# Both ends of a fused image-tokens, mixer and soft-expert kernel: the opening in pieces, the last weights in halves

## The chip, the cores and the metric
One core of a Trainium2 chip runs the whole kernel. The metric is device time in microseconds. The core has TensorE (matrix products; its weight loads are listed apart as PEld), VectorE (DVE in the rows), ScalarE (ACT), GpSimd (POOL) and SyncE (SP), which here only issues DMAs. SP, ScalarE and GpSimd each issue DMAs from a queue of their own (SPq, ACTq).

## What is computed
```python
h = tokens(x)                      # 16x16 patches, stride 8, of 8 images 3x224x224: 27*27 patches -> 192, + b, cls, pos
h = concatenate([h, txt], axis=1)  # 730 + 128 = 858 rows of 192 for each of the 8 batches
h = h + attn(layernorm(h))         # a = xW1+b1, g = silu(xW2+b2), 4-tap causal conv of a, silu, (a*g)Wf + bf
y = ffn(layernorm(h))              # soft mixture of 64 experts
# ffn: xn = l2norm(x); logits = xn . (scale * l2norm(phi))
#      d = softmax over tokens, c = softmax over experts
#      xs = d^T xn;  hh = gelu(xs w1[n] + b1[n]);  ys = hh w2[n] + b2[n];  y = c ys
out = h + y
```
The state-space part of the mixer does not enter the output and is not computed. The experts' weights are 64 pairs of 192x768 and 768x192, 75 MB in fp32, and make most of what is read.

## The kernel before
Everything is written out by hand: five engine programs with semaphores, no scheduler. All data are fp32 (the mixer's input product splits each operand in a high and a low part, XH/XL and W0H/W0L/WRS).

**Opening.** SP issues the patch filter (Wt), the image of batch 0 in one DMA (X), the positions (PB, three pieces), the token bias and the class token (XN2), the text (H, batch 0 and then the other seven), the mixer's weights W0 and WR, then the constants (CHAN, BF, Wf, PHI, SC, b1T), the next image and the first four expert units. One semaphore, in_pos, counts all from PB to the text; in_const counts weights and constants together. ScalarE's x_order brings the image's three channels into the order that TensorE reads (XD). TensorE's embed (L457) makes six tiles of 122 tokens in three pairs: for each tile 3 channels times 2 row blocks accumulate. VectorE's keep_embed adds the positions (L912), count1 takes the statistics of each tile, scale1 aggregates, ScalarE's root1_ takes the root, shift1 the reciprocal and shift, norm1_ writes XN (L749), GpSimd's twice copies half of it, turn1 transposes on TensorE, keep_high and keep_low move the result out in two parts. TensorE then waits for all of it, for the rounded weights (W0H, W0L, WRS), for the phi work (phi_ready) and for ident2, and starts mixer_in (L494). On VectorE a chain of small operations makes FIX and CB2 from CHAN (the fix chain, L1067 to L1075), followed by the phi chain (L1080 to L1086).

**Batches.** In each of 8 batches TensorE runs mixer_in for three blocks of 128 channels with and without gate, then the embedding of the next batch, then mixer_out; the softmaxes of the batch before lie between. ScalarE's tap3 and VectorE's conv do the convolution, GpSimd's gate the product, add_bf (L399) adds the output bias to H, x_order on ScalarE and GpSimd orders the next but one image.

**Experts.** 64 units of 1152 KB, each one matrix of two experts, pass through 14 slots of STAGE. SP loads unit k when w_spent says that unit k - 14 has been used. Eight groups of eight experts: first(g) (L665), turn(g), VectorE's bias, gelu(g), second(g) (L688), the copy YS by ScalarE's keep_y (L886), and send: eight small DMAs (L283) that place each expert's rows in YB. The last group's are sent by SP and ScalarE, four each. Then VectorE adds the expert bias b2e to YB in four pieces (L1199), TensorE makes the output products (L712), VectorE adds them to H (L1203) and SP and ScalarE store the even and the odd batches, four DMAs each batch (L297 to L301). The order of the last adds, LAST, interleaves two batches.

## Time and profile before

| | |
|---|---|
| median of 3 runs | 568.22 us (566.52 to 570.11) |
| profiled execution | 567.98 us |
| its span in the trace | 565.9 us |
| TensorE busy | 466.2 us, 82% |
| VectorE / ScalarE / GpSimd busy | 50% / 38% / 28% |
| read / written in HBM | 88.46 / 5.27 MB |

### The profile page before, as it was taken

The page shows a single profiled execution, that of the slowest core. Times are in us where ns is not written, and L with a number is a line of the kernel's source. Part 1 is how long each engine was busy: PE and PEld are TensorE (multiplying, and loading weights), DVE is VectorE, ACT ScalarE, POOL GpSimd, SP SyncE. Part 2 cuts the span into 40 slices and gives each one's busy share as a digit, 9 for nine tenths or more (in the row PEclk, how much of TensorE's full clock was granted, in tenths as well). Part 3 has the DMA queues.
Part 4 walks back from the last instruction along what each step waited for, and adds up shares of the span by engine and source line. Part 5 has one row for each costly group of instructions (what it writes and reads, how often), then busy time and mean ns, then how long its engine had stood idle before and what let it go on. Part 6 is the DMA issues. An engine that isn't in the chain of part 4 may idle for free.

```text
span 565.9 us, 7743 instructions
## 1 busy us (share of the span) xinstructions
PE 466.2 (82%) x3000; PEld 363.1 (64%) x3000; DVE 280.8 (50%) x753; ACT 217.2 (38%) x352; POOL 157.0 (28%) x174
## 2 busy tenths in 40 slices
PE   0928999999999999999999998779767686576671
PEld 0927988999999999989989987634212122121261
DVE  0365579577696695785795787342010001000063
ACT  4154458367566564674573582213000001000100
POOL 7051444225225324513532231002033031130300
PEclk9967999999999999999999997559787778977987
DMA  6871020020110200200000277219999999999438
GB/s 211 280 284 59 1 83 1 1 83 2 30 53 2 84 1 0 83 2 1 0 2 1 89 304 295 93 56 362 409 399 418 406 402 420 401 411 395 187 117 258
DMA packets 22382, 94.63 MB, mean 167 GB/s; under 512 B 4047, under 2 KB 7696, under 8 KB 17226
## 3 DMA queue, kind: packets, MB, share of 16 engines
q1 hardware_dynamic: 19346, 91.12, 41.9%
q10 hardware_dynamic: 1208, 2.66, 1.4%
q0 software_dynamic: 1792, 0.36, 0.3%
q8 instruction: 23, 0.38, 0.3%
q14 instruction: 13, 0.11, 0.1%
HBM read 88.46 MB, written 5.27 MB: 166 GB/s over the span
## 4 chain that ended last, share of the span: by engine, by line
PE 56%; DMA 20%; DVE 13%; ACT 4%; SPq 3%; issue 1%; ACTq 0%; DVEq 0%
DMA STAGE<-in_ew 19%; PE PS L457 17%; PE PS L494 10%; PE PS L507 8%; PE PS L665 3%; PE PS L688 3%; PE PS L534 2%; PE PS L533 2%; DVE CV L953 2%; DVE H L1203 2%; PE PS L552 2%; SPq L262 2%; DVE XN L987 2%; PE PS L563 1%; DMA X<-in_xp 1%
## 5 line engine op out<-in xcount | busy, mean ns | idle before, releaser
L457 PE MATMUL PS<-Wt,XD 128*122 128x192 f32 x576 | 100.0, 333 | 13.5 <-ACT XD L730 13.5
L457 PEld LDWEIGHTS PS<-Wt,XD 128*122 128x122 f32 x576 | 95.5, 189 | 14.2 <-issue 13.5
L688 PE MATMUL PS<-STAGE,HG 128*32 128x384 f32 x384 | 63.1, 644 | 32.0 <-DMA STAGE<-in_ew 30.9
L953 DVE SCALAR_TENSOR_TENSOR CV<-PS,CHAN,CV 128x857 f32<-128x857 f32 (+2 forms) x72 | 79.8, 1108 | 10.7 <-ACT CV L766 8.7
L405 POOL TENSOR_TENSOR AG<-AG,CV 128x732 f32<-128x732 f32 x24 | 50.9, 2119 | 109.2 <-ACT CV L777 109.2
L283 POOL DMA_DIRECT2D YB<-YS x56 | 30.0, 544 | 134.4 <-ACT YS L886 134.4
L688 PEld LDWEIGHTS PS<-STAGE,HG 128*32 128x32 f32 x384 | 17.3, 140 | 74.3 <-DMA STAGE<-in_ew 46.0
L507 PE MATMUL PS<-Wf,AG 128*122 128x192 f32 (+1 forms) x336 | 60.5, 334 | 0.0
L665 PE MATMUL PS<-STAGE,XPD 128*32 128x384 f32 x384 | 47.4, 568 | 13.5 <-DMA STAGE<-in_ew 12.3
L507 PEld LDWEIGHTS PS<-Wf,AG 128*122 128x122 f32 (+1 forms) x336 | 55.9, 191 | 0.1
L1162 DVE TENSOR_TENSOR HB<-PS,b1T 128x64 f32<-128x64 f32 x48 | 7.1, 218 | 79.7 <-PE PS L675 79.7
L494 PE MATMUL PS<-XH,W0H 128*128 128x512 f32 x96 | 37.5, 390 | 7.2 <-DVE PHN L1086 6.4
L665 PEld LDWEIGHTS PS<-STAGE,XPD 128*32 128x32 f32 x384 | 14.4, 125 | 41.9 <-issue 20.7
L886 ACT ACTIVATE YS<-PS 128x384 f32<-128x384 f32 x8 | 3.9, 491 | 86.8 <-PE PS L688 86.8
L415 POOL COPY XD<-X 128x762 f32<-128x762 f32 x14 | 21.9, 1592 | 53.6 <-PE PS L457 53.6
L494 PE MATMUL PS<-XH,W0L 128*128 128x512 f32 x96 | 35.0, 365 | 0.0
L494 PE MATMUL PS<-XH,WRS 128*128 128x512 f32 x96 | 35.0, 364 | 0.0
L494 PE MATMUL PS<-XL,W0H 128*128 128x512 f32 x96 | 34.9, 363 | 0.0
L494 PE MATMUL PS<-XL,WRS 128*128 128x512 f32 x96 | 34.6, 363 | 0.0
L1152 DVE COPY HS<-PS 128x384 f32<-128x384 f32 x8 | 4.5, 558 | 52.8 <-PE PS L665 52.8
L777 ACT ACTIVATE CV<-CV,CB 128x858 f32<-128x858 f32 x24 | 24.3, 1011 | 13.4 <-DVE CV L956 13.1
L766 ACT ACTIVATE CV<-PS,CHAN 128x858 f32<-128x858 f32 x24 | 23.4, 977 | 9.4 <-PE PS L494 9.2
(126 smaller groups left out, 784.2 us busy)
## 6 DMA issues: line engine op xcount, KB each, us to landing
STAGE<-in_ew SPq DMA_DIRECT2D x64, 1152.0 KB, 22.3
X<-in_xp SPq DMA_DIRECT2D x8, 1134.0 KB, 5.1
out<-H SPq DMA_DIRECT2D x4, 504.0 KB
out<-H ACTq DMA_DIRECT2D x4, 504.0 KB
YB<-YS POOLq DMA_DIRECT2D x56, 6.0 KB, 5.2
H<-in_txt SPq DMA_DIRECT2D x1, 672.0 KB
Wt<-in_wt SPq DMA_DIRECT2D x1, 576.0 KB, 3.8
PB<-in_pos SPq DMA_DIRECT2D x1, 544.5 KB
```

Of the source, the lines that this page charges most:

```text
L262: sp.dma_start(STAGE[:, s, :], ew1[e0:e0 + 2, :, :].rearrange("e (q c) h -> (e q) (c h)", c=3)).then_inc(staged[s], 16)
L283: eng.dma_start(YB[n:n + EXP + 1:EXP, :, :], YS[TILE * p + B * k:TILE * p + B * k + B, g % 2, k * D:(k + 1) * D]).then_inc(sent, 16)
L405: nc.gpsimd.tensor_tensor(img, img, tiles_of(CV[:, c, :]), ALU.mult).then_inc(ag_ready, 1)
L415: nc.gpsimd.tensor_copy(XD[:, c, :, :], src).then_inc(xd_ready, 1)
L457: mm = nc.tensor.matmul(bank(E_BANK[q])[0:ROWS, k * D:(k + 1) * D], XD[:, c, j, a:a + ROWS], Wt[:, c, r, :], start=(c + r == 0), stop=(c + ...
L494: mm = nc.tensor.matmul(bank(first + n)[:, 0:hi - lo], w[:, cols], x[:, s, lo:hi], start=(part == 0 and k == 0), stop=(part == 1 and k == 1))
L507: mm = nc.tensor.matmul(bank(O_BANK[q])[0:rows, k * D:(k + 1) * D], AG[:, c, tile_cols(t)], Wf[:, c, :], start=(c == 0), stop=(c == CT - 1))
L665: mm = nc.tensor.matmul(bank(H_BANK + n)[TILE * p:TILE * p + TILE, 0:HID], XPD[:, g % 2, p, c, :], STAGE[:, (u + p) % SLOTS, at:at + HID], ...
L688: mm = nc.tensor.matmul(bank(Y_BANK + g % 2)[TILE * p:TILE * p + TILE, 0:2 * D], HG[:, j, 2 * B * p:2 * B * p + TILE], w, start=(j == 0), ...
L766: nc.scalar.activation(CV[:, c, :], wide(U_BANK[c]), ACT.Identity, scale=CHAN[:, c, TAPS - 1:TAPS]).then_inc(last_tap, 1)
L777: nc.scalar.activation(CV[:, c, :], CV[:, c, :], ACT.Silu, bias=CB2[:, c, :]).then_inc(c_silu, 1)
L953: nc.vector.scalar_tensor_tensor(out=cv[:, d:SEQ], in0=wide(U_BANK[c])[:, 0:SEQ - d], scalar=CHAN[:, c, k:k + 1], in1=cv[:, d:SEQ], op0=AL ...
```

## The change
- **Image.** Batch 0's image comes in two DMAs (the first third, for channel 0, and the rest), the patch filter in two from ScalarE's queue, which also takes over the token bias and CHAN. Channel 0 is ordered by ScalarE, 1 by VectorE, 2 by GpSimd. GpSimd's clearing of H is split: batch 0 ahead of its copy, the other seven behind.
- **First tiles.** TensorE runs tiles 0 to 3 of batch 0 channel by channel into four banks, waiting for each channel alone; tiles 4 and 5 follow as before.
- **First norm.** Statistics, root, shift and norm of batch 0 go in two parts: tiles 0 to 3, then 4 to 6, with the evictions between them. A table for the root is loaded ahead of the first use.
- **Semaphores and order of loads.** Weights (in_w), text of batch 0 (in_txt0) and of the others (in_txt) get counters of their own. The mixer's weights go ahead of the text; the text of batches 1 to 7 goes behind the constants.
- **Phi.** The root of phi and its three VectorE operations move to batch 0 (after ScalarE's second table load, after VectorE's keep_out(0, 3)). A copy is left out of the fix chain.
- **Experts.** turn(g + 1) goes ahead of second(g). The last unit comes in two halves by rows of w2; the last second runs pairs 0 and 1, then pairs 2 and 3, and waits for the second half from its fourth step. VectorE's keep_last takes the result out in two halves and adds the expert bias B2L there (eight small loads by GpSimd); the other 56 experts' bias is added to YB ahead of that in two operations. b2e is loaded four units earlier.
- **Last sends and outputs.** The two queues take pairs 0, 2 and 1, 3. TensorE runs 14 products without use, then waits for the sends alone. The adds go batch by batch.

```diff
-        LAST = [(b + k, 2 * q, min(2, TILES - 2 * q)) for b in range(0, B, 2) for q in range(4) for k in range(2)]
+        LAST = [(b, 2 * q, min(2, TILES - 2 * q)) for b in range(B) for q in range(4)]
...
-                sp.dma_start(Wt[:, :, :, :], wt).then_inc(in_wt, 16)
-                load_x(0)
+                x0 = xp[0, :, :, :].rearrange("p c n -> p (c n)")
+                sp.dma_start(X[:, 1:RUN * SPAN], x0[:, 0:RUN * SPAN - 1]).then_inc(in_x0[0], 16)
+                sp.dma_start(X[:, RUN * SPAN:1 + CH * BLOCKS], x0[:, RUN * SPAN - 1:CH * BLOCKS]).then_inc(in_x0[1], 16)
...
-                for k in range(SLOTS, EXP):
+                for k in range(SLOTS, EXP - 1):
...
+                sp.wait_ge(w_spent, EXP - SLOTS)
+                load_w2_part(sp, (EXP - 1) % SLOTS, EXP - 2, range(0, KJ // 2))
+                load_w2_part(sp, (EXP - 1) % SLOTS, EXP - 2, range(KJ // 2, KJ))
...
+                for c in range(CH):
+                    pe.wait_ge(xd0[c], 1)
+                    if c < 2:
+                        pe.wait_ge(in_wt[c], 16)
+                    for t in range(FIRST):
+                        for r in range(2):
+                            a, j = divmod(r * GRID + t, RUN)
+                            mm = nc.tensor.matmul(bank(FIRST_BANK[t])[0:ROWS, 0:D], XD[:, c, j, a:a + ROWS], Wt[:, c, r, :],
+                                                  start=(c + r == 0), stop=(c + r == CH))
+                        if c == CH - 1 and t % 2:
+                            mm.then_inc(emb_done, 1)
...
                 pe.wait_ge(w0_ready, 1)
                 pe.wait_ge(wr_ready, 1)
-                pe.wait_ge(phi_ready, 1)
-                pe.wait_ge(mask_ready, 4)
-                pe.wait_ge(two_ready, 1)
...
                 for g in range(NG - 1):
+                    turn(g + 1)
                     second(g)
-                    turn(g + 1)
...
+                for _ in range(14):
+                    nc.tensor.matmul(bank(0)[:, 0:P], ident[:, :], ident[:, :], start=True, stop=True)
+                pe.wait_ge(yb_ready, 2)
+                pe.wait_ge(last_sent, GROUP * 16)
...
                 act.wait_ge(eps_ready, 1)
-                root1_(0)
-                norm1_(0)
-                for q in range(4):
-                    keep_high(0, q)
+                root1_(0, slice(0, FIRST), first_root)
+                norm1_(0, range(FIRST))
+                keep_high(0, 0)
+                keep_high(0, 1)
+                root1_(0, slice(FIRST, TILES))
+                norm1_(0, range(FIRST, TILES))
+                keep_high(0, 2)
+                keep_high(0, 3)
                 x_order(1)
-                act.wait_ge(phi_len, 1)
-                nc.scalar.activation(pn[:, :], pn[:, :], ACT.Sqrt).then_inc(phi_root, 1)
...
+                def keep_last(half):
+
+                    rows, g = slice(half * EXP, (half + 1) * EXP), NG - 1
+                    dve.wait_ge(w_spent, spent(g, 1) - PAIRS // 2 * (1 - half))
+                    dve.wait_ge(in_b2l, GROUP * 16)
+                    wait(dve, ys_sent[g % 2], g // 2 * GROUP * 16)
+                    nc.vector.tensor_tensor(YS[rows, g % 2, :].rearrange("p (k d) -> p k d", k=2), bank(Y_BANK + g % 2)[rows, 0:2 * D].rearrange("p (k d) -> p k d", k=2),
+                                            B2L[rows, :].unsqueeze(1).broadcast_to([EXP, 2, D]), ALU.add).then_inc(ys_ready, 1)
...
+                dve.wait_ge(ys_sent[0], NG // 2 * GROUP * 16)
+                dve.wait_ge(ys_sent[1], (NG // 2 - 1) * GROUP * 16)
+                for h in range(2):
+                    r = slice(h * EXP, h * EXP + EXP - GROUP)
+                    nc.vector.tensor_tensor(YB[r, :, :], YB[r, :, :], b2e[r, :].unsqueeze(1).broadcast_to([EXP - GROUP, B // 2, D]), ALU.add).then_inc(yb_ready, 1)
+                keep_last(0)
+                keep_last(1)
```

## Rows read from the trace of the kernel before

**Rows 1.** The page: GB/s moved in 40 equal slices of the span.
```profile
GB/s 211 280 284 59 1 83 1 1 83 2 30 53 2 84 1 0 83 2 1 0 2 1 89 304 295 93 56 362 409 399 418 406 402 420 401 411 395 187 117 258
```

**Rows 2.** The chain of waits, to 100 us: start us, us, what.
```profile
1.21 6.34 DMA X<-in_xp
...
8.93 4.43 ACT XD L730 x3
...
13.49 14.44 PE PS L457 x72
...
44.47 14.18 PE PS L494 x60
...
83.54 2.12 DVE XN L987 x7
```

**Rows 3.** The timeline near the end: start us, us, engine, line, operation.
```profile
526.29 4.27 POOL L283 DMA_DIRECT2D YB<-YS  x8 [19.21 <-ACT YS L886]
...
531.57 4.06 PE L688 MATMUL PS<-STAGE,HG 128*32 128x384 f32 x42 [2.37 <-DMA STAGE<-in_ew]
...
542.78 1.02 DVE L1203 TENSOR_TENSOR H<-PS,H 128x384 f32<-128x384 f32 x2 [0.93 <-PE PS L712]
...
545.58 0.36 SPq L297 DMA_DIRECT2D out<-H  x1
```

**Rows 4.** The chain of waits at the end.
```profile
538.77 1.79 DMA YB<-YS
...
541.10 2.98 PE PS L712 x16
```

**Rows 5.** Windows at the end: engine busy (count), granted clock, DMA share, GB/s.
```profile
541.00:546.00 5.00, 4.90 (x42) 4.90 (x44) 3.81 (x11) 0.00 (x0) 0.00 (x0) 0.68 0.00 0
546.00:551.00 5.00, 4.58 (x48) 3.52 (x44) 5.00 (x14) 0.00 (x0) 0.00 (x0) 1.00 0.90 268
```

**Rows 6.** The same windows in the opening, TensorE first.
```profile
13.00:18.00 5.00, 4.51 (x14) 4.54 (x15) 0.23 (x1) 0.34 (x1) 0.00 (x0) 1.00 1.02 287
18.00:23.00 5.00, 5.00 (x30) 5.00 (x30) 2.00 (x4) 0.00 (x0) 0.00 (x0) 1.00 0.73 162
```

**Rows 7.** The timeline of the opening.
```profile
1.60 7.77 POOL L385 MEMSET H<- 32x9216 f32 x1
...
3.58 6.97 SPq L313 DMA_DIRECT2D XN<-in_cls  x1
...
14.48 1.10 SPq L310 DMA_DIRECT2D AG<-in_w  x2
...
17.77 0.36 DVE L1037 TENSOR_TENSOR PB<-PB,XN 122x192 f32<-122x192 f32 x1 [17.77 <-DMA H<-in_txt]
...
31.82 0.96 DVE L1057 TENSOR_TENSOR W0L<-W,W0H 128x768 fp32r<-128x768 f32 x1
31.92 3.17 ACT L749 ACTIVATE XN<-H,SMALL 128x192 f32<-128x192 f32 x7 [0.47 <-DVE SMALL L933]
...
36.00 0.61 ACT L757 ACTIVATE XH<-PS 128x488 fp32r<-128x488 f32 x1 [0.91 <-PE PS L470]
...
43.11 0.55 DVE L1082 RECIPROCAL pr<-pn 96x64 f32<-96x64 f32 x1 [0.32 <-ACT pn L823]
```

**Rows 8.** GpSimd's last small DMA of L283 (530.02), its time to landing.
```profile
DMA to landing us min/median/max: 2.7/2.7/2.8
```

**Rows 9.** Single lines, durations ns min/median/max, first and last start.
```profile
L421 POOL COPY XN<-XN x1: 875/875/875, 33.0 to 33.0; 128x128 f32<-128x128 f32 x1
...
L421 POOL COPY XN<-XN x4: 236/293/294, 74.7 to 76.9; 128x128 f32<-128x128 f32 x3, 128x64 f32<-128x64 f32 x1
...
L1067 DVE TENSOR_TENSOR XS<-CHAN x1: 2167/2167/2167, 39.3 to 39.3; 128x3 f32<-128x3 f32 x1
...
L399 POOL TENSOR_TENSOR H<-H,BF x8: 3039/3044/3052, 38.4 to 317.7; 128x1344 f32<-128x1344 f32 x8
```

More of the change, by code:

```diff
@@ L384, in _, with twice @@
                 pool.wait_ge(id_ready, 2)
-                nc.gpsimd.memset(H[96:P, :, 0:RUN, :], 0.0).then_inc(zeroed, 1)
+                nc.gpsimd.memset(H[96:P, 0, 0:RUN, :], 0.0).then_inc(zeroed, 1)
                 pool.wait_ge(zeroed, 1)
+                pool.wait_ge(in_x0[1], 16)
+                nc.gpsimd.tensor_copy(XD[:, 2, :, :], X[:, 2 * BLOCKS:2 * BLOCKS + RUN * SPAN].rearrange("p (i j) -> p j i", j=RUN)).then_inc(xd0[2], 1)
+                pool.wait_ge(xd0[2], 1)
+                nc.gpsimd.memset(H[96:P, 1:B, 0:RUN, :], 0.0).then_inc(zeroed, 1)
+                pool.wait_ge(zeroed, 2)
+                def twice(b):
+                    for q in range(4):
+                        t = slice(2 * q, min(2 * q + 2, TILES))
+                        pool.wait_ge(norm1, b * TILES + t.stop)
+                        nc.gpsimd.tensor_copy(XN[:, t, D:2 * P], XN[:, t, P:D]).then_inc(xn_twice, 1)
+                twice(0)
+                pool.wait_ge(xn_twice, 4)
                 nc.gpsimd.memset(X2T[HALF:HALF + 1, :, :, :], 0.0).then_inc(mask_ready, 1)
@@ L438, in _ @@
                 nc.gpsimd.memset(XPD[:, :, :, :, :], 0.0).then_inc(xpd_zero, 1)
+                pool.wait_ge(ce_ready, B)
+                nc.gpsimd.memset(B2L[:, :], 0.0).then_inc(b2l_zero, 1)
+                pool.wait_ge(b2l_zero, 1)
+                for k in range(GROUP):
+                    at = TILE * (k // 2) + B * (k % 2)
+                    pool.dma_start(B2L[at:at + B, :], eb2[EXP - GROUP + k:EXP - GROUP + k + 1, :].broadcast_to([B, D])).then_inc(in_b2l, 16)
                 for g in range(NG - 1):
@@ L735, in keep_cls, with root1_ @@
                     nc.scalar.activation(H[0:1, b, 0, :], PB[0:1, 0, :], ACT.Identity).then_inc(cls_done, 1)
-                def root1_(b):
-                    act.wait_ge(mean1, (b + 1) * TILES)
-                    nc.scalar.activation(rs1[:, :], mv1[:, :, 1], ACT.Sqrt, bias=eps).then_inc(root1, 1)
+                def root1_(b, tiles=slice(0, TILES), done=root1):
+                    act.wait_ge(mean1, b * TILES + tiles.stop)
+                    nc.scalar.activation(rs1[:, tiles], mv1[:, tiles, 1], ACT.Sqrt, bias=eps).then_inc(done, 1)
                 def root2_(s):
@@ L911, in keep_embed @@
                     dve.wait_ge(emb_done, b * 3 + q + 1)
-                    nc.vector.tensor_tensor(H[0:ROWS, b, 2 * q:2 * q + 2, :], pair(E_BANK[q], ROWS), PB[0:ROWS, 2 * q:2 * q + 2, :], ALU.add).then_inc(emb_used, 1)
+                    src = pair(E_BANK[q], ROWS)
+                    if b == 0 and q < 2:
+                        src = PS[0:ROWS, FIRST_BANK[2 * q]:FIRST_BANK[2 * q] + 2, 0:D]
+                    nc.vector.tensor_tensor(H[0:ROWS, b, 2 * q:2 * q + 2, :], src, PB[0:ROWS, 2 * q:2 * q + 2, :], ALU.add).then_inc(emb_used, 1)
                 def keep_cls(b):
@@ L921, in count1, with scale1, shift1 @@
                         nc.vector.bn_stats(st1[:, t, :], H[:, b, t, :]).then_inc(stats1, 1)
-                def scale1(b):
-                    dve.wait_ge(stats1, (b + 1) * TILES)
+                def scale1(b, tiles=range(TILES)):
+                    dve.wait_ge(stats1, b * TILES + tiles.stop)
                     wait(dve, norm1, b * TILES)
-                    for t in range(TILES):
+                    for t in tiles:
                         nc.vector.bn_aggr(mv1[:, t, :], st1[:, t, :]).then_inc(mean1, 1)
-                def shift1(b):
-                    dve.wait_ge(root1, b + 1)
-                    nc.vector.reciprocal(rs1[:, :], rs1[:, :]).then_inc(rstd1, 1)
-                    dve.wait_ge(rstd1, b * 2 + 1)
-                    nc.vector.scalar_tensor_tensor(out=nm1[:, :], in0=mv1[:, :, 0], scalar=-1.0, in1=rs1[:, :], op0=ALU.mult, op1=ALU.mult).then_inc(rstd1, 1)
+                def shift1(b, tiles=slice(0, TILES), rooted=root1, done=rstd1):
+                    dve.wait_ge(rooted, b + 1)
+                    nc.vector.reciprocal(rs1[:, tiles], rs1[:, tiles]).then_inc(done, 1)
+                    dve.wait_ge(done, b * 2 + 1)
+                    nc.vector.scalar_tensor_tensor(out=nm1[:, tiles], in0=mv1[:, tiles, 0], scalar=-1.0, in1=rs1[:, tiles], op0=ALU.mult, op1=ALU.mult).then_inc(done, 1)
                 def keep_low(b, q):
```

209 lines of the change are left out of this document (119 added, 90 removed).

## The prediction

> **What bounds the kernel now.** I read the page first, for the shape of the span. The bandwidth row [rows 1] has three parts: an opening of 44 us with little going on, batches in which TensorE is busy and the DMA almost idle, and from about 382 us a stretch at 400 to 420 GB/s that is the expert weights streaming in. Then I read the chain of waits over the first 60 us and around the end, the timelines beside it, and the granted clock.
>
> The opening is a single file of steps [rows 2]. The image lands at 7.55 us, ScalarE orders its three channels one after another (4.43 us), TensorE starts at 13.49 and embeds for 14.44 us; then come statistics, root, norms, transposes, and at last the small fix and phi work on VectorE, and only at 44.47 us does the first mixer product start. From there TensorE is on the chain through all batches, so what the opening saves is handed on. It is handed on through the expert part too: the weight stream begins when the first expert product gives slots back, and it runs at its own rate whatever the time it starts.
>
> The end is again a single file [rows 3, 4]: the last weights let TensorE run 4.06 us from 531.57, ScalarE copies, eight small DMAs go out, the last lands at 540.56, a bias add, products from 541.10, 32 adds, stores from 545.58 to the end. While the stores run the DMA engines are 90% busy at 268 GB/s [rows 5], so the stores are bound by transfer, and the end moves with the first store.
>
> **Opening, step by step.** Times are on the clock of the profiled execution.
>
> - Image and patch filter. The bytes are the same, only split over two queues. By the landing of 7.55 us for all of it, the first third of the image with the filter beside it should be down at about 4.8. ScalarE should have its four DMA issues and the table load behind it by then. One channel takes it 4.43/3 = 1.5 us, so channel 0 is ready at 6.3. Channels 1 and 2 go to VectorE and GpSimd at 7.6; I bound each by 1 to 3 us, since no row of before has them side by side, and take 9.2 for the later one.
> - TensorE. In its first window 14 records took 4.51 us, 0.32 each; in the next 30 took 5.00, 0.167 each [rows 6]. The granted clock prints as 1.00 in both, so I go by the durations: half speed for 4.5 us, then full. Channel 0 of four tiles is 16 records: 14 at 0.32 and 2 at 0.167, from 6.4 to 11.2. Channels 1 and 2 need 16 x 0.167 = 2.7 each, to 13.9 and 16.6, and both copies are long done. The last two tiles (24 records, 4.0 us) end at 20.6, against 27.93: 7.3 us earlier.
> - Positions. VectorE could not add them before 17.77, because one semaphore counted the large text load too [rows 7]. That load moves behind the constants. But SP's issue of the class token stalled 6.97 us, to 10.55, and it stays where it is, so the positions land no sooner than about 12.5. The adds are over by 14.2, before the first pair of tiles (15.2). Hidden, with 1 us of cover.
> - Mixer weights. In before the last pair was issued at 14.48 [rows 7], behind the text. Now it goes out around 13.5. A landing takes between 2.7 us for a small one [rows 8] and 6.34 with the queue full [rows 2]; I take 4.5, 18.0. ScalarE rounds them, twice 768 columns, some 0.85 each where VectorE takes 0.96 for as many [rows 7], to 19.7 and takes the first root at 20.0; VectorE's statistics of four tiles are ready at 18.2, so the weights, not the embedding, are what is late here, by 1.5 us.
> - First norm, first part. VectorE's reciprocal and shift end at 20.4, four norms at 3.17/7 = 0.45 each [rows 7] end at 22.2, GpSimd's copies and the transposes follow inside that, and two evictions of 0.61 end at 23.6.
> - Second part. VectorE has the last two tiles, the text tile and the aggregates done by 23.5 (the constants land at about 21). Second root 23.9, shift 24.5, three norms to 26.0, transposes to 26.7, evictions to 27.4. The mixer starts at 27.5. Every one of these steps crosses two engines, and I add 0.5 us for waits not counted: 28.0 against 44.47, **-16.5**. Bounds: 26.5 if the weights land when the embedding is ready; 32.5 if queue or copies cost 4.5 us more.
> - Fix and phi. The phi chain (reciprocal 0.55 [rows 7] and the two small operations after it, 1.16 us with their gaps) leaves the path at the start and is put at the end of batch 0 on VectorE, ahead of the statistics and norms of batch 0's output. Those are on the chain of waits ([rows 2], the row of 83.54), so I count them in full: **+1.1** (0 to 1.2).
> - The fix chain stays ahead of the first tap. The mixer used to wait for it; now it has 4 us of the first mixer product as cover, and ScalarE's copy of the next image 1.6 us of that. It is worth nothing in itself, but what GpSimd does meanwhile matters. In before its first add, of three columns, took 2.167 us, and it ended with GpSimd's addition of 3.04 us; a GpSimd copy took 875 ns beside a two-input VectorE operation and 293 ns elsewhere [rows 9]. So these two hold each other up. By my times VectorE reaches the fix at about 28.6, just when GpSimd, after four small memsets, begins two copies of 1.5 us and then the 3.04 us addition. If only a copy or two comes between, the fix ends at about 32, and the tap it gates is due at 32.0: 0 to 1 us. If the addition comes between as well it ends at 35.5, 3.5 late, with little slack. I take **+1.0** (0 to 4).
>
> The Trainium skill (SBUF — State Buffer, section Who interferes with whom) states this as a lock: a VectorE instruction with two SBUF inputs and a GpSimd one that reads SBUF exclude each other for a whole instruction, while a GpSimd instruction that only writes doesn't count. By it the memset moved behind the image copy (7/8 of the 7.77 us of [rows 7], 9.2 to 16.0) would cost the position adds nothing; if it did hold them, they would be over at 17.5 and the mixer would start some 2 us later. The trace agrees on the first half [rows 9] and has no case of the second.
>
> **Middle.** The transposes of the next group move ahead of the second product. In the stream TensorE waits for weights, so 1 us of transposes is hidden; slots come back later by 1.6 us only in the first group, with some eight loads queued ahead of them. Biases of the last group cost GpSimd eight small issues while it would wait anyway. Zero (-0.5 to +1.5).
>
> **End, step by step.**
> - Last product. The transposes being done, group 7's activations are ready at 526.5, not 527.6. Four column groups make one step of 0.32 us, twelve steps in 4.06 us; two of them alone should take the same steps, so pairs 0 and 1 run 526.6 to 530.5, pairs 2 and 3 take 1.9 us for the first half (down by then) and 1.9 for the second, to 534.3, against 535.64.
> - VectorE is the next one late. It must wait for group 6's last small DMA, issued at 530.02 with 2.7 us to land [rows 3, 8], so it starts the bias adds at 532.8; two of 768 columns cost 0.96 each, as W0L's 768 columns did [rows 7]; then two copies, each 0.51 like an output add of that size (1.02 for two): 535.2 and 535.7. In before the sends began at 536.18. Of the 1.3 us above 0.5 is left.
> - Sends. ScalarE's four issues, from 536.18, had the last one's start at 538.77, and the landing behind the last issue's start 1.79 [rows 4]. From 535.2 the last starts at 537.8 and lands at 539.5. TensorE starts then, not after another add: 539.6 against 541.10, **-1.5**.
> - Clock. First outputs came 1.68 us after the start, at the low clock (0.68 granted over 541 to 546, [rows 5]). The 14 filler products (3 us) shorten the idle time from 5.5 to 2.3 us; if the clock holds it is 0.85: **-0.8** (0 to -0.8).
> - Order. The first store now needs three adds of one batch, not five of two interleaved ones: TensorE gives a pair each 0.65 us, so it goes at 542.3 and the old one went at 545.58: another **-1.0**. A batch is then added in 1.7 us and stored in some 2.3, so the stores stay the bound.
> Sum of the end: -3.3 (-0.5 to -5).
>
> Sum: -16.5 + 1.1 + 1.0 + 0 - 3.3 = -17.7. The profiled execution took 567.98 (span 565.9, 2.1 around it), 0.24 under the median of 568.22, so 567.98 - 17.7 = 550.3; on the median 550.5.
>
> **Rivals.**
> 1. The lock decides: the fix chain waits for copies and addition, TensorE stalls 3 us in batch 0 and the conv chain with it, 2 to 4 more than I took: 553.5. For it: both rows of [rows 9], and the near coincidence of times. Against: 1 us either way separates them. (The Trainium skill's rule above, if it holds in full, gives this time.)
> 2. The opening is bound by arrivals: positions, weights or constants land 4 to 6 us after my times, since the issues wait in SP's queue. Mixer at 33, 555. For it: the 6.97 us stall [rows 7]. Against: the first slice of the span moved 211 GB/s and the next two 280 [rows 1], so there is room.
> 3. The end gives nothing: VectorE's adds and the split sends eat the half-load's gain, fillers run at the low clock (6 us, to 540.3) and hold the products: 553.5.
> 4. Slower: TensorE has scattered work before the mixer, with gaps at 20.6 and 23.6, and stays at half speed in batch 0 (in before it rose 4.5 us after 44.47). At half speed a record takes twice the time [rows 6], so each us of work costs one more. From 18 us of low work on, beyond the 4.5 of before, the loss exceeds the gain; batch 0's 14.18 us of mixer and its embedding of some 12 would give 576. Against: after TensorE's start in before the records were short 4.5 us later [rows 6].
> 5. It doesn't do what it says: the work moved out of the opening comes back in batch 0 since VectorE and ScalarE are the bound there: 562 or so. Against: TensorE is busy 14.18 us without a break from 44.47.
>
> **Numbers.** Forecast (546 to 552.5) 0.50; rival 1 0.15; rival 2 0.15; rival 3 0.06; better than 546 0.06; rival 5 0.05; rival 4 0.03. The range of eight in ten is 546 to 557.5. A measurement of this kernel tells about 1% from no change; faster by over 1% is under 562.5: 0.93; same 0.04; slower 0.03.
>
> **What would show it.** Right: the first product at about 6.5 us; embedding over at 20 to 21; first mixer product at 27 to 29; batch 1's norm to tap chain 1.1 us longer; the stream as before in length; TensorE's last expert product over 2.8 us after the last load; first store some 3 us nearer to it. Wrong: a fix operation of VectorE longer than 1 us with TensorE idle behind it; a late load under VectorE's or ScalarE's first wait; output stores with pauses.

## The result, and the profile after

The changed kernel took 558.22 us (median of four, 557.74 to 559.11) against 568.2 (566.52 to 570.11) for the kernel before: ratio 0.9825 [0.9801, 0.9849]. It is faster by 10 us. I had forecast 550.5 and a range of 546 to 557.5; the time lies 0.7 above the range. The forecast for the sign held; the size did not. The profiled execution took 558.24, with a span of 556.4 (before: 567.98 and 565.9). Of all runs below one is far off: one of the four with 25 fillers took 693.16 us at a granted clock of 0.64 in place of 0.92, and its time and ratio are given without it.

The page of the kernel after, GB/s in 40 slices, answers to [rows 1]: the opening is three slices, then the batches start.

```profile
GB/s 203 287 358 2 84 1 0 85 2 1 83 2 2 83 1 1 84 1 1 2 0 2 220 300 246 85 31 410 408 403 406 418 400 420 401 400 406 185 128 255
```

The chain of waits of the kernel after, first 60 us (start us, us, what), answers to [rows 2]:

```profile
3.18 12.38 DMA XN<-in_cls
...
31.08 1.49 DVE XS L1142
32.59 3.02 DVE XS L1142
36.25 0.98 ACT CV L819
...
39.82 7.69 PE PS L522 x30
47.51 11.71 PE PS L485 x72
```

The image and ScalarE's ordering of it are gone from the head of the chain; the class token's DMA stands there. Three tiny adds of the fix (XS, L1142) are on it, and TensorE comes back only at 39.82. The timeline of the same kernel (start us, us, engine, line, operation, and in brackets the idle time before with its releaser) shows why:

```profile
15.58 0.36 DVE L1107 TENSOR_TENSOR PB<-PB,XN 122x192 f32<-122x192 f32 x1 [6.54 <-DMA XN<-in_cls]
...
28.95 0.77 PE L522 MATMUL PS<-XH,W0H 128*128 128x512 f32 x1 [0.61 <-ACT XH L813]
...
29.42 3.11 POOL L443 COPY XD<-X 128x762 f32<-128x762 f32 x2
29.49 1.56 DVE L1142 TENSOR_TENSOR XS<-CHAN 128x3 f32<-128x3 f32 x1
...
32.49 3.09 POOL L427 TENSOR_TENSOR H<-H,BF 128x1344 f32<-128x1344 f32 x1
32.59 3.01 DVE L1142 TENSOR_TENSOR XS<-XS,CHAN 128x3 f32<-128x3 f32 x1
...
36.25 0.98 ACT L819 ACTIVATE CV<-PS,CHAN 128x858 f32<-128x858 f32 x1 [5.93 <-DVE CB L1149]
...
39.82 0.57 PE L522 MATMUL PS<-XH,W0H 128*128 128x512 f32 x1 [2.79 <-ACT AG L826]
```

What to see: the first mixer product is at 28.95 (before 44.47), but the first tap, of ScalarE at 36.25, was released by the fix after 5.93 us in which ScalarE did nothing. The fix's three adds of three columns each took 1.56, 1.48 and 3.01 us and ended with the GpSimd operation that ran at that moment. TensorE later stood still for 2.79 us.

The end of the kernel after, timeline, answers to [rows 3, 4]:

```profile
516.82 0.49 ACT L950 ACTIVATE YS<-PS 128x384 f32<-128x384 f32 x1 [10.63 <-PE PS L733]
...
517.60 4.28 POOL L294 DMA_DIRECT2D YB<-YS  x8 [21.14 <-ACT YS L950]
...
524.29 1.94 DVE L1288 TENSOR_TENSOR YB<-YB,b2e 56x768 f32<-56x768 f32 x2 [16.38 <-issue]
525.08 3.39 PE L751 MATMUL PS<-ident 128*128 128x128 f32 x28
526.25 1.14 DVE L1249 TENSOR_TENSOR YS<-PS,B2L 64x384 f32<-64x384 f32 x2
526.83 2.29 SPq L294 DMA_DIRECT2D YB<-YS  x4
526.84 3.31 ACTq L294 DMA_DIRECT2D YB<-YS  x4
531.38 4.22 PE L762 MATMUL PS<-YB,CTt 64*128 64x192 f32 x28 [2.90 <-DMA YB<-YS]
...
535.86 0.36 SPq L303 DMA_DIRECT2D out<-H  x1
```

The windows of the kernel after (busy us and count of TensorE, its weight loads, VectorE, ScalarE, GpSimd; granted clock; DMA share; GB/s) answer to [rows 5]:

```profile
39.80:43.50 3.70, 3.68 (x11) 3.23 (x12) 3.59 (x5) 1.85 (x2) 1.51 (x1) 0.54 0.04 17
525.50:528.50 3.00, 2.97 (x27) 2.78 (x25) 1.83 (x3) 0.00 (x0) 0.00 (x0) 1.00 0.01 3
531.40:535.30 3.90, 3.90 (x28) 3.90 (x28) 1.14 (x3) 0.00 (x0) 0.00 (x0) 0.56 0.00 0
536.00:541.00 5.00, 3.33 (x38) 3.04 (x40) 4.91 (x12) 0.00 (x0) 0.00 (x0) 1.00 0.84 257
```

The granted clock is near one half in two places where it matters: behind the stall of 2.79 us, and at the first output products. (It is also 0.50 for the first 4.25 us of the mixer; the kernel before had some 4.5 us of that too.) It was full during the fillers, and 2.90 us after they had ended the products still began at it: it was 0.74 from 531.38 to 531.90 and 0.50 from there to 535.00.

**Where the 9.5 us of span come from.** The same event in both traces, and how much earlier it is:

```
event                                      before   after    shift   step
first mixer product                         44.47   28.95   -15.52   opening      -15.5
embedding of batch 1 starts                 58.66   47.51   -11.15   fix and lock  +4.4
last norms of batch 0's output, first       83.54   73.47   -10.07   phi           +1.1
first expert product                       376.19  366.71    -9.48   batches       +0.6
ScalarE's copy of group 6 (YS)             525.51  516.82    -8.69   stream        +0.8
first output product                       541.10  531.38    -9.72   last product  -1.0
first store                                545.58  535.86    -9.72   clock, order   0
end of the span                            565.9   556.4     -9.5    stores        +0.2
```

### The profile page after: what moved, and what is told of

The parts are those of the page before. It is cut to its first block, busy times and chain, and to the rows that moved or that the text cites. A ratio compares the mean times of both kernels' runs of the same rounds, so it can differ in the third digit from the quotient of the medians.

```text
span 556.4 us, 7818 instructions
## 1 busy us (share of the span) xinstructions
PE 467.4 (84%) x3028; PEld 367.6 (66%) x3028; DVE 287.7 (52%) x755; ACT 212.3 (38%) x350; POOL 163.7 (29%) x185
## 4 chain that ended last, share of the span: by engine, by line
PE 53%; DMA 20%; DVE 13%; ACT 4%; issue 4%; SPq 3%; ACTq 0%; POOL 0%; DVEq 0%
DMA STAGE<-in_ew 17%; PE PS L485 15%; PE PS L522 9%; PE PS L535 9%; PE PS L707 4%; PE PS L565 3%; PE PS L564 2%; DVE CV L1020 2%; DMA XN<-in_cls 2%; PE PS L583 2%; DVE XN L1054 2%; PE PS L762 2%; PE PS L733 2%; SPq L268 1%; PE PS L596 1%
## 5 line engine op out<-in xcount | busy, mean ns | idle before, releaser
L485 PE MATMUL PS<-Wt,XD 128*122 128x192 f32 x528 | 89.6, 328 | 0.0
L485 PEld LDWEIGHTS PS<-Wt,XD 128*122 128x122 f32 x528 | 85.2, 185 | 0.7
L707 PE MATMUL PS<-STAGE,XPD 128*32 128x384 f32 x384 | 58.4, 636 | 27.8 <-DMA STAGE<-in_ew 26.7
L733 PE MATMUL PS<-STAGE,HG 128*32 128x384 f32 x384 | 48.9, 529 | 15.1 <-DMA STAGE<-in_ew 14.0
L707 PEld LDWEIGHTS PS<-STAGE,XPD 128*32 128x32 f32 x384 | 16.6, 138 | 65.4 <-DMA STAGE<-in_ew 38.3
L733 PEld LDWEIGHTS PS<-STAGE,HG 128*32 128x32 f32 x384 | 15.5, 116 | 44.4 <-DMA STAGE<-in_ew 22.4
L945 ACT ACTIVATE HS<-PS 128x384 f32<-128x384 f32 x8 | 3.9, 492 | 72.2 <-PE PS L707 72.2
L830 ACT ACTIVATE CV<-CV,CB 128x858 f32<-128x858 f32 x24 | 24.3, 1012 | 14.1 <-DVE CV L1023 13.7
```

Source lines behind the costliest of these rows:

```text
L485: mm = nc.tensor.matmul(bank(E_BANK[q])[0:ROWS, k * D:(k + 1) * D], XD[:, c, j, a:a + ROWS], Wt[:, c, r, :], start=(c + r == 0), stop=(c + ...
L707: mm = nc.tensor.matmul(bank(H_BANK + n)[TILE * p:TILE * p + TILE, 0:HID], XPD[:, g % 2, p, c, :], STAGE[:, (u + p) % SLOTS, at:at + HID], ...
L733: mm = nc.tensor.matmul(bank(Y_BANK + g % 2)[TILE * p:TILE * p + TILE, 0:2 * D], HG[:, j, 2 * B * p:2 * B * p + TILE], w, start=(j == 0), ...
L830: nc.scalar.activation(CV[:, c, :], CV[:, c, :], ACT.Silu, bias=CB2[:, c, :]).then_inc(c_silu, 1)
```

## The experiments

Each time is a median with its ratio to the kernel before, run on the same chip beside it (567.88 to 568.65 in these sets); the edits are against the changed kernel, and `...` marks lines left out. Stretches within a kernel are from its one trace.

**GpSimd's copies held back.** If the fix chain is slow only because of what GpSimd does beside it, then holding GpSimd until the chain is done should give back the whole stall.

```diff
                 pool.wait_ge(mask_ready, 4)
+                pool.wait_ge(fix_ready, 1)
                 x_order(1)
```

> The changed kernel, with one wait more: GpSimd begins its copies of the next image and the output bias only when the fix chain is done (fix_ready). Theory of the shared port: in the changed kernel the three small adds of the fix chain took 1.56, 1.5 and 3.0 us because each stood behind one GpSimd instruction (copy, copy, addition); with GpSimd held back each takes 0.17 us, the fix is done at about 30.7 us, the first tap starts at 33 us when its product is ready, TensorE's wait of 2.8 us ahead of the second gate product goes, and so does the half-speed stretch behind it: 4.4 us in all, about 553.8. Rival: the adds are slow by themselves or wait for something else than GpSimd (a load, ScalarE): they stay long and the time stays at 558.

553.12 us, ratio 0.9735 [0.9695, 0.9776], span 549.4. The timeline of this kernel at the fix:

```profile
29.02 0.77 PE L523 MATMUL PS<-XH,W0H 128*128 128x512 f32 x1 [0.61 <-ACT XH L814]
...
29.56 0.15 DVE L1143 TENSOR_TENSOR XS<-CHAN 128x3 f32<-128x3 f32 x1
...
30.85 3.09 POOL L443 COPY XD<-X 128x762 f32<-128x762 f32 x2 [1.42 <-DVE CB L1150]
...
33.03 0.98 ACT L820 ACTIVATE CV<-PS,CHAN 128x858 f32<-128x858 f32 x1 [2.67 <-PE PS L523]
```

The same adds take 0.15 us, and the first tap waits for the product again, not for the fix. The mixer of batch 0 runs 14.41 us in one piece from 29.02, where the changed kernel needed 18.56 from its start to the next embedding. One wait more on an engine that nobody waits for here is worth 5.1 us by the medians; 4.1 of that can be seen at batch 1's embedding (43.44 against 47.51).

**The fix chain earlier.** The other way to have the chain alone: in VectorE's idle time ahead of the positions, with its constants counted by a semaphore of their own.

```diff
+                dve.wait_ge(in_chan, 16)
+                for k in range(1, TAPS):
...
+                nc.vector.tensor_tensor(CB2[:, :, :], CB2[:, :, :], CHAN[:, :, TAPS:TAPS + 1], ALU.add).then_inc(fix_ready, 1)
                 dve.wait_ge(in_pos, N_POS)
...
-                for k in range(1, TAPS):
...
-                nc.vector.tensor_tensor(CB2[:, :, :], CB2[:, :, :], CHAN[:, :, TAPS:TAPS + 1], ALU.add).then_inc(fix_ready, 1)
```

> The changed kernel with the whole fix chain moved to VectorE's idle time behind its image copy (9 to 15 us), CHAN on a counter of its own. GpSimd then runs a copy until 10.4 us and a memset of 6.8 us after it. Theory of the shared port with memsets exempt: the first add waits at most for the end of the copy, 1.4 us, the others take 0.17 us beside the memset, fix done before 13 us, and the time falls by the same 4.4 us as with the extra wait, to about 553.8. If memsets lock as well, one add takes until 17.3 us, position adds come 1.7 us later and the gain is some 2.5 us, 555.7. Rival (fix operations slow by themselves): they take over 1 us each here too, but hidden, so the time still falls while the rows show long adds.

553.44 us, 0.9738 [0.9703, 0.9772], span 552.2. The lines from the loop to the sum into CB2 are the ones that move. Its timeline:

```profile
10.38 6.81 POOL L404 MEMSET H<- 32x8064 f32 x1
11.34 0.17 DVE L1110 TENSOR_TENSOR XS<-CHAN 128x3 f32<-128x3 f32 x1 [2.43 <-DMA CHAN<-in_chan]
...
29.52 3.12 POOL L443 COPY XD<-X 128x762 f32<-128x762 f32 x2
29.58 1.61 DVE L1152 TENSOR_TENSOR ident<-ident 128x64 f32<-128x64 f32 x1
```

The adds take 0.17 us in the middle of GpSimd's memset, which only writes. Of what was left behind, one operation with two inputs (L1152) met the copies and took 1.61, with nobody waiting for it: batch 0's mixer ran 13.90 us unbroken from 29.05, and batch 1's embedding began at 42.95 against 47.51 in the kernel after.

**The class token's wait.** The text bias ahead of it goes to 127 partitions, and the SP issue behind it took 7.96 us. Only 122 rows of a tile are used, so 121 rows are enough.

```diff
-place(XN2[1:P, 1, :], tb.unsqueeze(0).broadcast_to([P - 1, D]))
+place(XN2[1:ROWS, 1, :], tb.unsqueeze(0).broadcast_to([ROWS - 1, D]))
```

> The changed kernel; the token bias goes to rows 1 to 121 of the position correction instead of 1 to 127 (rows 122 to 127 are never read). Theory: 127 rows have no divisor up to 16 but 1, so this load and the class token behind it run on one DMA engine, which holds SP's queue for 7.96 us and lands at 15.55 us; 121 rows spread over 11 engines, the issue takes 0.4 us, the positions land by 9 us, the mixer weights about 6 us sooner, and what is late next is the first four tiles of TensorE (16 to 17.5 us). First mixer product 1 to 1.5 us earlier than 28.95, 557. Rival: the queue is full of image bytes and the stall stays with the same landing, no change.

557.1 us, 0.9808 [0.9775, 0.9841], span 554.8. Its timeline:

```profile
3.38 0.33 SPq L321 DMA_DIRECT2D XN<-in_cls  x1
...
9.93 6.81 POOL L404 MEMSET H<- 32x8064 f32 x1
13.36 0.36 DVE L1107 TENSOR_TENSOR PB<-PB,XN 122x192 f32<-122x192 f32 x1 [4.90 <-DMA XN<-in_cls]
...
15.42 1.44 DVE L984 COPY H<-PB 1x192 f32<-1x192 f32 x1
```

The issue fell from 7.96 to 0.33 us, the landing moved by 2.2 us only (15.58 to 13.36), and the first eviction began 2.2 us earlier too (14.82 against 17.04), but the mixer at 27.95, only 1.0 earlier. The rest was lost again: the copy of the class row, 0.25 us in the kernel after, now met the memset and took 1.44. By medians the 1.1 us are not told from nothing; the trace shows them at the mixer's start.

The Trainium skill (DMA: Bandwidth & Descriptors, section Why a DMA increments its semaphore by 16 and not by 1) says that a DMA uses the largest number of engines up to 16 that divides its partitions; its own example is 1 for 127. By that rule the load ahead sits on one engine, and with 121 rows on 11. The change in the issue, 7.96 to 0.33, is in line with it; no run here shows on how many engines either load ran.

**The turn of the next group behind the product,** as it was before, for the 0.8 us that the stream became longer.

```diff
-                    turn(g + 1)
                     second(g)
+                    turn(g + 1)
```

> The changed kernel with the transposes of the next expert group behind the second product again, as before. From the first expert product to the end of group 6 the changed kernel took 150.1 us and the one before 149.2. If the new order delays the slots and so the stream, these 0.9 us come back here, but group 7's last activation is 1 us later again, which was hidden behind the small sends of group 6: about 557.5. Rival: the stream's 0.9 us are scatter of the transfer rate: the stretch stays at 150, and the time is 558.2 or up to 1 us more.

557.88 us, 0.9821 [0.9779, 0.9863], span 556.1: no difference. From the first expert product to ScalarE's copy of group 6 it is 149.3 us before, 150.1 after, and 151.1 here, where the turn stands as before. The other kernels, all with the turn moved, have 149.3 to 150.8. So the 0.8 us are scatter of the stream and not the turn. One row of its end bears on the clock:

```profile
531.68 3.95 PE L762 MATMUL PS<-YB,CTt 64*128 64x192 f32 x28 [2.13 <-DMA YB<-YS]
```

TensorE had been idle for 2.13 us. The clock was 0.76 from 531.60 to 533.60 and 0.54 from there to 536.30: it was still full at the first products and fell among them.

**The old end on the new opening.** Whole last unit, one pass, copies and adds by ScalarE and VectorE as before, interleaved batches, no fillers; only the turn stays.

```diff
-        LAST = [(b, 2 * q, min(2, TILES - 2 * q)) for b in range(B) for q in range(4)]
+        LAST = [(b + k, 2 * q, min(2, TILES - 2 * q)) for b in range(0, B, 2) for q in range(4) for k in range(2)]
...
-for pairs in ((range(PAIRS),) if g < NG - 1 else (range(0, 2), range(2, PAIRS))):
+for pairs in (range(PAIRS),):
...
```

> The changed kernel with the end of the kernel before: last unit in one load, one pass of the last product, result taken out by ScalarE, four sends each, four bias adds on all 64 experts, no filler products, adds of two batches interleaved, biases loaded as before; the transposes stay ahead of the second product. By the account from the two traces the new end is worth 0.9 to 1.1 us, all of it before the output products start: 559.3. By the sum of the prediction it was worth 3.3: 561.5. If the end gives nothing: 558.2.

562.29 us, 0.9875 [0.9848, 0.9902], span 559.7. Its timeline at the end:

```profile
523.58 5.49 PE L720 MATMUL PS<-STAGE,HG 128*32 128x384 f32 x42 [2.03 <-DMA STAGE<-in_ew]
...
534.56 6.74 PE L745 MATMUL PS<-YB,CTt 64*128 64x192 f32 x46 [5.50 <-DVE YB L1271]
```

It is 4.1 us slower than the kernel after by medians, 3.3 by the spans. By the copy of group 6 (517.30 against 516.82) it had lost 0.5 of that: its stretch behind the stall took 8.71 us and not 7.69, and some of it was made good. Its last product then ran at 0.74 of the full clock, 5.49 us for the 42 records that took 4.06 at 1.00 before [rows 3]. From the copy of group 6 to the first output product it has 17.26 us, the kernel before 15.59, the one after 14.56. So the new end is worth 1.0 us against the end as it ran before, and up to 2.7 where the old one meets the low clock. The two-pass form is less exposed to that: with group 6's sends left alone, the eight traces that have it take 14.1 to 14.6 us for this stretch, the three with one pass 15.6 to 17.3.

**The phi chain back in the first norm's shadow.** On top of the early fix, ScalarE's root and VectorE's three operations stand ahead of the first tap and not behind batch 0.

```diff
                 x_order(1)
+                act.wait_ge(phi_len, 1)
+                nc.scalar.activation(pn[:, :], pn[:, :], ACT.Sqrt).then_inc(phi_root, 1)
                 act.wait_ge(fix_ready, 1)
...
```

> The kernel with the early fix chain (553.4) and the phi chain too put back behind the last small operations of the opening, where VectorE now waits for the first tap: VectorE's reciprocal, scale and product and ScalarE's root, ahead of the first tap. Theory: at the end of batch 0 these cost 1.1 us on VectorE's chain; here they are under the first mixer product, so batch 1's norms start 1.1 us sooner and the time is 552.3. Rival: the path through VectorE at the turn of batches 0 and 1 has a parallel path through TensorE, so less than 0.5 comes back.

551.73 us, 0.9706 [0.9678, 0.9734], span 549.8. Its timeline:

```profile
32.28 3.11 POOL L427 TENSOR_TENSOR H<-H,BF 128x1344 f32<-128x1344 f32 x1
32.42 3.12 DVE L1159 TENSOR_TENSOR PHN<-PHI,pr 96x128 f32<-96x128 f32 x1
```

Batch 1's norms come 1.07 us earlier after its embedding (24.89 us, in the kernel after 25.96, before 24.88), as the term of +1.1 had it. But one product of 0.29 us now met GpSimd's addition and took 3.12; the next embedding began 0.43 later than with the fix alone. Each operation with two inputs that is placed there has to be looked at by itself.

**More fillers.** Twenty-five in place of fourteen rounds, so that TensorE is busy until the small DMAs land.

```diff
-for _ in range(14):
+for _ in range(25):
```

> The changed kernel with 25 filler products in place of 14. In the changed kernel they end at 528.5 us, TensorE is idle for 2.9 us, and over 531.4 to 535.3 the granted clock is 0.56: the first store comes 4.48 us after the first output product, as long as in the kernel before. Theory: 25 fillers (6.1 us) end at about 531.2, the clock stays at 1.00, three pairs of output tiles take 0.65 us each in place of 1.25, the first store comes 2.6 us after the first product, and since the stores are bound by transfer the end moves by the same 1.9 us: 556.3. Rival: the stores don't follow, since the later ones are held by the adds: below 0.5 us.

557.76 us (median of three runs), 0.9785 [0.9742, 0.9829], span 555.9. Its timeline:

```profile
532.05 2.54 PE L762 MATMUL PS<-YB,CTt 64*128 64x192 f32 x28 [0.25 <-DMA YB<-YS]
...
534.86 0.36 SPq L303 DMA_DIRECT2D out<-H  x1
```

The first 28 records (14 products) take 2.54 us in place of 4.22, the first store goes 2.8 us after the first product in place of 4.5, but from the first product to the end it is 23.9 in place of 25.0: of the 1.7 us 1.1 are left. The median can't tell that from nothing, and from the first store to the end the fourteen traces scatter from 20.0 to 22.5 us. But with everything else in its place, the clock alone moved the first store by 1.7 us.

**The sends of group 6 on two queues.** SP takes four of GpSimd's last eight.

```diff
-                for g in range(NG - 1):
+                for g in range(NG - 2):
                     send(pool, g, ys_sent[g % 2])
+                send(pool, NG - 2, ys_sent[0], range(0, PAIRS // 2))
...
+                send(sp, NG - 2, half_sent, range(PAIRS // 2, PAIRS))
                 send(sp, NG - 1, last_sent, range(0, 1))
...
```

> The changed kernel; of group 6's eight small sends the last four go out from SP, on a counter of their own, so that GpSimd issues four (2.2 us) in place of eight (4.3 us). Theory: VectorE's bias adds wait for GpSimd's last send to land (524.3 us) and TensorE's last product ends at 525.1; with the sends down at about 522.2 the adds end at 524.1, the second half is taken out right behind the product at 525.7 in place of 527.4, and the output products start 1.7 us sooner: 556.5. Rival: SP's queue still holds the last weights then, and the four sends land later than GpSimd's would have: no gain or a loss.

556.95 us, 0.9791 [0.9765, 0.9817], span 554.4. Its timeline:

```profile
531.17 2.54 PE L764 MATMUL PS<-YB,CTt 64*128 64x192 f32 x28 [2.04 <-DMA YB<-YS]
...
533.98 0.36 SPq L303 DMA_DIRECT2D out<-H  x1
```

The first output product comes 13.71 us after the copy of group 6 and not 14.56: the adds of VectorE had waited for GpSimd's eighth send, and began 6.69 us after the copy in place of 7.47. And with 2.04 us of idle time before the products, not 2.90, the full clock was still granted, with the same 14 fillers. The medians don't tell this kernel from the changed one.

**The interleaved order of the output adds** alone, for the term of -1.0.

```diff
-        LAST = [(b, 2 * q, min(2, TILES - 2 * q)) for b in range(B) for q in range(4)]
+        LAST = [(b + k, 2 * q, min(2, TILES - 2 * q)) for b in range(0, B, 2) for q in range(4) for k in range(2)]
...
```

> The changed kernel with the output adds of two batches interleaved again, all else as changed. The prediction gave the new order 1.0 us. But TensorE makes both batches' tiles pair by pair in either order and in both traces the first store came 4.48 us after the first output product at the low clock. Theory: the third pair of tiles sets the first store, not the number of adds ahead of it, so the order is worth nothing at half speed: 558.2, with the first store 4.4 to 4.7 us after the first product (at full clock up to 0.7 us more than in the new order). By the prediction: 559.2.

557.65 us, 0.9803 [0.9773, 0.9834], span 557.6. The timeline has the first output product at 530.63 and the first store at 535.06, 4.4 us apart as in the kernel after (4.48), at a granted clock of 0.59 from 530.60 to 534.80. Here the adds come in twos:

```profile
531.92 1.02 DVE L1294 TENSOR_TENSOR H<-PS,H 128x384 f32<-128x384 f32 x2 [5.27 <-PE PS L762]
533.20 1.02 DVE L1294 TENSOR_TENSOR H<-PS,H 128x384 f32<-128x384 f32 x2 [0.26 <-PE PS L762]
```

VectorE waits for TensorE ahead of each two. The order is worth nothing at this clock. (The span is longer than the changed kernel's because this trace has 22.5 us from its first store to the end, the most of all; the kernel before and the old end, with the same order, have 20.3.)

**One pass over the last unit,** which also comes in one load again; the rest of the new end is kept.

```diff
-for pairs in ((range(PAIRS),) if g < NG - 1 else (range(0, 2), range(2, PAIRS))):
+for pairs in (range(PAIRS),):
...
```

> The changed kernel with the last unit in one load and the last product in one pass over four pairs. By the traces TensorE's last product ended 2.35 us after the last load's landing in the changed kernel, 4.1 in the one before, and in the kernel with the old end 5.5, there at half speed. Theory: halves are worth 1.7 us of TensorE at least, but VectorE's adds (ready 1.1 us after TensorE in the changed kernel) take 1.1 of it: products start 0.6 us later if the clock is full, 2 us later if the last product runs at half speed: 558.8 to 560.2. Rival: no difference, since the sends are bound by VectorE alone.

559.08 us, 0.9822 [0.9795, 0.9849], span 557.1. Its timeline:

```profile
521.90 6.69 PE L727 MATMUL PS<-STAGE,HG 128*32 128x384 f32 x42 [2.31 <-DMA STAGE<-in_ew]
...
533.18 2.54 PE L756 MATMUL PS<-YB,CTt 64*128 64x192 f32 x28 [1.27 <-DMA YB<-YS]
...
535.99 0.36 SPq L303 DMA_DIRECT2D out<-H  x1
```

The first output product is 17.24 us after the copy of group 6, 2.7 later than with halves; part of that is the clock of the last product, 0.50 from 521.90 to 525.20, where the kernel before had 1.00. And still the end comes only 0.9 later by the medians: here TensorE was idle for just 1.27 us before it, the clock was full, and the first store followed after 2.8 us. The halves' gain and the clock pay for each other; the 0.9 alone is inside the scatter.

**All together.** Early fix, early phi chain with GpSimd held until it is done, 121 rows with the class row copied by ScalarE, split sends; then the same with 20 fillers.

```diff
                 pool.wait_ge(mask_ready, 4)
+                pool.wait_ge(phi_ready, 1)
                 x_order(1)
...
```

> The changed kernel with all that the runs so far point to: fix chain in VectorE's idle time in the opening, phi chain behind it before the first tap and GpSimd held until it is done, token bias on 121 rows, the class token's copy by ScalarE (VectorE's copy stood 1.2 us behind the memset in the run with 121 rows), four of group 6's sends by SP. Sum from the single runs: fix 4.4, phi 1.1, rows 1.0 and copy 0.7, sends 1.7 to 2.5: 9 to 9.7 us under 558.2, 549. Rival: the mixer weights are what is late once the positions are not, so rows and copy bring 1.0 and not 1.7: 549.7.

> The same with 20 filler products in place of 14. The output products start some 13.7 us after group 6's last product; 20 fillers (4.8 us) end about 1.5 us before that, so if the idle time is what lets the clock fall, the first store comes 2.6 us after the first product in each run. With 14 the idle time is some 2.9 us and the clock may or may not hold: this kernel is 0 to 1 us faster than the other. Rival: the stores' end doesn't follow, equal.

548.1 us, 0.9641 [0.9613, 0.9668], span 545.1, and 547.24, 0.9619 [0.9591, 0.9646], span 547.0: two kernels that the times don't tell apart, both some 10 to 11 us under the change and 3.6 to 3.8% under the kernel before. The chain of waits of the first of them, with 14 fillers:

```profile
2.15 10.92 DMA CHAN<-in_chan
...
27.67 13.54 PE PS L525 x60
```

The constants of the channels now stand at the head, the mixer starts at 27.67 and isn't broken. At the end of this kernel's timeline the clock is full after 1.75 us of idle time:

```profile
521.89 2.54 PE L765 MATMUL PS<-YB,CTt 64*128 64x192 f32 x28 [1.75 <-DMA YB<-YS]
...
524.70 0.36 SPq L303 DMA_DIRECT2D out<-H  x1
```

## Why the prediction was wrong, point by point

**The step that failed most is the fix chain beside GpSimd:** I took +1.0 (0 to 4), it measured +4.4. The mechanism was right and was rival 1; the size was not. My sum let only a copy or two come between, by times that I trusted to 1 us. VectorE reached the fix at 29.49 (forecast 28.6), 0.07 behind GpSimd's first copy, and I had not counted that the chain's adds depend on each other: each of the three ended with a GpSimd operation, and by the time it was over GpSimd had begun the next. That is 6.1 us for 0.5 us of work. So what came is the other case of my sum, the one in which the addition comes between as well: I had the fix over at 35.5 in it, and it was over at 36.23, 3.2 us after the time at which the tap started when GpSimd was held back (33.03). I had priced that case at 3.5 and taken 1.0. And the sum had the stall alone. TensorE was idle for 2.79 us, then ran at 0.54 for 3.7 us: its next 30 records took 7.69 us, where ten records in the full stretch just before took 1.95, so 5.9 for thirty, and the same thirty took 6.05 in the kernel before: 1.6 to 1.8 more. 2.8 + 1.6 is the 4.4, above my upper end. Removing what GpSimd does beside it gave all of it back, in two ways that share no edit (the mixer of batch 0 then took 14.41 and 13.90 us, and 14.19 in the kernel before).

The Trainium skill's rule that I weighed (SBUF — State Buffer, section Who interferes with whom) is borne out by both: an add of two SBUF inputs took 0.15 to 0.17 us alone and beside a memset, 1.48 to 3.01 beside a copy or an addition. I had used it for one instruction at a time. Its half on memsets, which no row of before showed, holds for the position adds: 0.36 and 1.15 us, as before, inside the memset from 10.49.

**Opening:** forecast -16.5, measured -15.5. First product 6.59 (6.4 forecast), embedding over at 21.6 (20.6), weights of the mixer 17.4 (18.0), all near. The miss is one that I had written down as hidden: positions landed at 15.5, not 12.5, and the first eviction waited for the adds to 17.0. With 121 rows the mixer began 1.0 earlier, as much as the miss. The stalled issue in [rows 7] was the sign, and I had the data down 2 us after its end where they took 4.4.

**Phi:** forecast +1.1, measured +1.08, and moved back it gave 1.07. Right. **Middle and stream:** forecast 0 (-0.5 to +1.5), measured +1.4 (+0.6 in the batches, +0.8 in the stream). The turn is not the stream's 0.8; with it moved that stretch scatters from 149.3 to 150.8. The 0.6 of the batches is not all scatter: from batch 2's mixer to batch 3's it is 41.06 to 41.10 us in the changed kernel and ten others, and 40.85 to 40.86 in the kernel before and both combined ones. What costs these 0.2 was not tried, and stays open. Another 0.3 lies behind the start of the last batch's mixer, where the traces scatter from 52.8 to 54.2.

**End:** forecast -3.3, measured -0.8. The first output product came -1.0 and not -1.5; VectorE's wait for GpSimd's last send, from 524.29, was as I had it. The other two terms were worth nothing in the changed kernel.

Clock (-0.8): the fillers ran at full clock and ended at 528.47, the products began 2.90 us later and ran at 0.56, so the first store was again 4.48 us behind them, to the hundredth as before. I had written the condition, "if the clock holds", and put an idle time of 2.3 us under it. With 2.04 and less it held, in three kernels of the end and both combined ones. In six others TensorE had been idle for 2.13 to 2.70 us. There too the first products found the full clock and it fell among the next ones: the first store came 3.45 to 4.43 us behind the first product. So 2.3 would not have been enough for all of it. The size was off as well: the full clock brings the first store 1.7 us nearer, since three steps lie ahead of it and I had counted one.

Order (-1.0): I took the count of VectorE's adds to set the first store. But TensorE still computes the products of both batches of a pair side by side, two tiles of each, in either order. At the low clock such a step takes 1.28 us (adds at 532.79 and 534.07 in the kernel after; pairs of adds at 542.78 [rows 3] and 544.06 in the one before), which is enough for two adds of 0.51, so the third step decides in both. Putting the order back changed nothing. At the full clock VectorE adds without a pause (32 adds in 14.56 us), so two adds more ahead of the first store would cost some 1.0 us there; that is an estimate, and was not tried.

My two terms together had the first store 2.7 us behind the first product, and where the clock held it came after 2.80 to 2.81 in five traces: both hung on the clock.

**Rivals.** 1, the lock, is what happened, and at 553.5 I had it 4.7 too low, since every other term was taken at its forecast. 2, arrivals, in part: 1.0 of its 4 to 6. 3, no gain at the end, nearly: three quarters of it. None was the whole; three went the same way, while my range took in one or two at a time. 4 (slower) did not come (its 576 counts the 4.5 us of low clock that the kernel before has too; less that, its own rule gives some 572): at 34 us, 5 us after the mixer's start, the products of 512 columns were again 0.23 us apart. The low clock came once more behind the stall, for 3.7 us and not for a batch. 5 did not come either: the work moved to batch 0 cost its 1.1.

## What to carry to other kernels

When a change moves a chain of short VectorE operations with two SBUF inputs beside GpSimd's copies, cost each of them with the whole GpSimd operation beside it, not the chain once; a wait that holds GpSimd back, where nobody needs it, gave 5.1 us here by the medians and 4.1 by the trace. Count a stall of TensorE with the stretch at half speed behind it. Of a set of terms that all have bounds on one side, take the likeliest sum from inside the bounds and not from their good ends.

## What the runs showed of the hardware that I had not expected

- A stall of 2.79 us in a busy TensorE was followed by 3.7 us at a granted clock of 0.54. Before the output products idle times of 0.25, 0.56, 1.27, 1.75 and 2.04 us left 28 records at 2.54 to 2.55 us, and 2.90 us left them at 4.22. Between them the traces have 2.13, 2.44, 2.46, 2.53 and 2.61 us with 3.95, 3.85, 3.65, 3.54 and 4.02: lost in part, and not in the order of the idle times. So the same number of fillers gains or gains nothing by when the small DMAs land.
- A copy of one row of 192 columns, one SBUF input, took 1.44 us beside a memset of GpSimd and 0.25 behind it, while adds with two inputs passed the same memset at 0.17 to 1.15 us, their usual time. The Trainium skill (SBUF — State Buffer, section Who interferes with whom) says that copies can enter a mode that takes the ports shared with GpSimd and blocks it, or is blocked, for a whole instruction, where an instruction with two inputs clashes with GpSimd's reads only; both numbers agree with that.
- A small DMA issue of SP took 7.96 us behind a load to 127 partitions and 0.33 us behind the same load to 121, yet the data came only 2.2 us earlier.
